# Move pass of a graph network: table rows looked up in SBUF beside gathers, and z products in row groups of TensorE

### Which function is being tuned?

```python
h = jax.nn.elu(h @ stn3_w + stn3_b)
t = h @ stn4_w + stn4_b                                   # [12500, 3]
new_pseudo = jnp.clip(pseudo + t[col] - t[row], 0.0, 1.0) # [200000, 3]
basis2, idx2 = spline_basis(new_pseudo)
...
z = jnp.einsum('ni,kio->nko', x, W).reshape(N * K, Fout)  # conv_w: [125, 32, 32]
gathered = z[col[:, None] * K + idx]
msg = jnp.einsum('es,eso->eo', basis, gathered)
```

### What does the change do?

The pass walks in rings of eight chunks. Of the eight tiles of a chunk five are still gathered. For the other three a node number is cut into its low seven bits and its block number. `prepare_by_source` writes these and the edges' own rows as bf16 in a new tensor `turns`, 14 numbers for each edge lane. SyncE loads a chunk's row of it into all 128 partitions (3,584 bytes in each). ScalarE builds the one-hots already transposed, `relu(1 - (x - partition)^2)`, and a second array `far` that is zero at the edge's block and huge elsewhere. TensorE adds `far` and the three bf16 parts of the table `look` (98 blocks by 3 values, 294 columns) in PSUM, and VectorE takes the minimum over the blocks. VectorE's one-hots, the transposes and their copies fall away.

For z, four blocks of nodes now lie in the four groups of 32 partitions. Each of ten parts of 480 columns is four float32 products, one in each row group, into four banks of PSUM. ScalarE copies two of the banks and VectorE the other two, and SyncE stores 960 KB for each part, in pieces of 1,920 bytes. Products and lookups each have one set of PSUM banks. `turn_quads` replaces `turn_blocks` ahead of the pass, and the weights are loaded four times, once into each row group.

```diff
 NEG = float(2.0 ** 100)
 KW = 2 * 25 * 3
 NZ = 2 * NI
-
+HIGH = 3
+LOW = CH - HIGH
+TURN = CH + 2 * HIGH
+
...
     dve.drain()
-def prepare_by_source(nc, k, rec, r1, r2):
+def prepare_by_source(nc, k, rec, r1, r2, turns):
     with Phase(nc, "pa") as ph:
...
         corners = ph.sb("corners", [P, PT, 2, 4])
         one = ph.sb("one", [P, 2, PIECE, R1["words"]])
         two = ph.sb("two", [P, 2, PIECE, R2["words"]])
+        turn = ph.sb("turn", [P, 2, PIECE, TURN], BF16)
+        col_i = ph.sb("col_i", [P, 3, PT], I32)
+        turn_rows = turns.rearrange("c (p t) -> c p t", t=TURN)
         loaded, computed, packed, stored = (
             [ph.sem(f"{n}{q}") for q in range(2)] for n in ("loaded", "computed", "packed", "stored"))
         rec3 = rec.rearrange("(c p t) w -> c p (t w)", p=P, t=CH)
...
                             dve.wait_ge(packed[0], i + 1)
                         else:
                             wait(dve, packed[1], i)
-                        wait(dve, stored[q], snap(dve, i * 32))
+                        wait(dve, stored[q], snap(dve, i * 48))
                         lo, col = r[:, q, :, 0], r[:, q, :, 1]
                         spline_cells(dve, r[:, q, :, 2:5], s)
...
                             dve.scalar_tensor_tensor(two[:, q, :, o:o + CH].bitcast(I32), by_chunk(col), rows, by_chunk(t[:, :]),
                                                      ALU.mult, ALU.add)
                         dve.tensor_copy(one[:, q, :, R1["col"]:R1["col"] + CH].bitcast(I32), by_chunk(col))
+                        dve.tensor_copy(col_i[:, 0, :], col)
+                        dve.drain()
+                        dve.tensor_scalar(col_i[:, 1, :], col_i[:, 0, :], P - 1, None, ALU.bitwise_and)
+                        dve.tensor_scalar(col_i[:, 2, :], col_i[:, 0, :], 7, None, ALU.logical_shift_right)
+                        dve.tensor_copy(turn[:, q, :, 0:CH], by_chunk(lo))
+                        dve.drain()
+                        for side in range(2):
+                            dve.tensor_copy(turn[:, q, :, CH + side * HIGH:CH + (side + 1) * HIGH],
+                                            by_chunk(col_i[:, 1 + side, :])[:, :, LOW:])
                         for dst, rr in ((one[:, q], R1), (two[:, q], R2)):
                             dve.tensor_copy(dst[:, :, rr["lo"]:rr["lo"] + CH], by_chunk(lo))
                             dve.tensor_copy(dst[:, :, rr["keep"]:rr["keep"] + CH], by_chunk(part(k["keep"], n, PT)))
...
                         act.wait_ge(packed[q], i + 1)
                         act.dma_start(piece_of(r1, n), one[:, q]).then_inc(stored[q], 16)
                         act.dma_start(piece_of(r2, n), two[:, q]).then_inc(stored[q], 16)
+                        act.dma_start(piece_of(turn_rows, n), turn[:, q]).then_inc(stored[q], 16)
                 looped(act, NC // PIECE // 2, body)
                 for q in range(2):
-                    act.wait_ge(stored[q], 32 * (NC // PIECE // 2))
+                    act.wait_ge(stored[q], 48 * (NC // PIECE // 2))
...
                 multiply(1, NB // G // 2 - 1)
...
+def turn_quads(nc, name, k, src, groups, dst):
     with Phase(nc, name) as ph:
         t_ps = [ph.ps(f"t{r}", [P, 512]) for r in range(2)]
+        transposed, moved = ph.sem("transposed"), ph.sem("moved")
+        rounds = [range(n, min(n + 4, groups)) for n in range(0, groups, 4)]
+        with nc.Block() as block:
+            @block.tensor
+            def _(pe):
+                for n, quads in enumerate(rounds):
+                    if n >= 2:
+                        pe.wait_ge(moved, n - 1)
+                    for g, b in enumerate(quads):
+                        ins = pe.transpose(t_ps[n % 2][:, g * P:(g + 1) * P], src[:, 4 * b:4 * b + 4, :].rearrange("p b f -> p (b f)"),
+                                           k["ident"][:, :])
+                    ins.then_inc(transposed, 1)
             @block.vector
             def _(dve):
+                for n, quads in enumerate(rounds):
+                    dve.wait_ge(transposed, n + 1)
+                    dve.tensor_copy(dst[:, quads.start * P:quads.stop * P], t_ps[n % 2][:, 0:len(quads) * P]).then_inc(moved, 1)
...
                 sp.wait_ge(stored, 16)
...
+def move_pass(nc, k, rec, r1, turns, table, look, spread, moved, turned_src, weights, z_table):
+    W, DEEP, PARTS = 4, 8, 10
+    PIECE_Z = weights.shape[1] // PARTS
+    KEPT = 5
+    QUADS = ((0, 1), (2,), (3,), (4,), (5, 6), (7,), (8,), (9,))
+    FAR = 2.0 ** 50
     with Phase(nc, "mv") as ph:
+        cols = ph.sb("cols", [P, DEEP, CH])
+        raw = ph.sb("raw", [P, DEEP, CH, WA])
+        tabs = ph.sb("tabs", [P, DEEP, CH, 3 * W], BF16)
+        turn = ph.sb("turn", [P, 4, P, TURN], BF16)
+        away = ph.sb("away", [P, P, CH + HIGH], BF16)
+        turned = ph.sb("turned", [P, 2, P, CH + HIGH], BF16)
+        far = ph.sb("far", [P, 2, P, HIGH], BF16)
+        far_part = ph.sb("far_part", [P, 1])
         own = ph.sb("own", [P, CH, W])
+        rows = ph.sb("rows", [P, 4, CH, W])
+        out = ph.sb("out", [P, 4, CH, 3])
         operand = ph.sb("operand", [P, 2, P])
+        z = [ph.sb(f"z{r}", [P, 4, PIECE_Z]) for r in range(KEPT)]
+        l_ps = ph.ps("l", [P, 512])
+        picks = ph.ps("picks", [P, HIGH, 512])
+        z_ps = ph.ps("z_ps", [P, 4, 512])
+        part_set = ph.sem("part_set")
+        picked = [ph.sem(f"picked{r}") for r in range(2)]
+        z_made, z_low, z_high, z_stored = ([ph.sem(f"{n}{g}") for g in range(PARTS)] for n in ("zm", "zl", "zh", "zs"))
+        loaded, gathered, turn_made, looked, finished, stored = (ph.ring(n, DEEP) for n in ("ld", "ga", "tu", "lo", "fi", "st"))
         rec3 = rec.rearrange("(c p t) w -> c p (t w)", p=P, t=CH)
         spread4 = spread.rearrange("(c t) (n w) -> c n t w", t=CH, w=3 * W)
+        z_quads = z_table.rearrange("(i g p m) f -> i p g (m f)", g=4, p=P, m=KW)
         with nc.Block() as block:
             @block.sync
             def _(sp):
                 def step(c, q, m):
+                    before, n4 = some_before(q, m, 4, DEEP)
                     wait(sp, finished[q], c(1, m - 1))
+                    wait(sp, turn_made[before], c(1, n4))
+                    n = chunk(c, q, m, DEEP)
+                    sp.dma_start(turn[:, q % 4].rearrange("p e t -> p (e t)"), at(turns, n).partition_broadcast(P)).then_inc(loaded[q], 16)
+                    sp.dma_start(cols[:, q, :], at(r1[:, :, R1["col"]:R1["col"] + CH], n)).then_inc(loaded[q], 16)
                     sp.dma_start(raw[:, q].rearrange("p t w -> p (t w)"), at(rec3, n)).then_inc(loaded[q], 16)
                     sp.dma_start(tabs[:, q], at(spread4, n)).then_inc(loaded[q], 16)
                 def store_z(c, q, m):
+                    for g in QUADS[q]:
+                        sp.wait_ge(z_low[g], c(1, m))
+                        sp.wait_ge(z_high[g], c(1, m))
+                        sp.dma_start(at(z_quads, c.i + (m - 1))[:, :, g * PIECE_Z:(g + 1) * PIECE_Z], z[g % KEPT][:, :, :]).then_inc(z_stored[g], 16)
+                def store(c, q, m):
+                    sp.wait_ge(finished[q], c(1, m))
+                    sp.dma_start(at(moved, chunk(c, q, m, DEEP)), out[:, q % 4].rearrange("p t w -> p (t w)")).then_inc(stored[q], 16)
+                stages(sp, [(0, step), (2, store_z), (4, store)], DEEP)
+                for q in range(DEEP):
+                    sp.wait_ge(stored[q], 16 * (NC // DEEP))
+                for g in range(PARTS):
+                    sp.wait_ge(z_stored[g], 16 * (NC // DEEP))
             @block.gpsimd
             def _(pool):
+                def gather(c, q, m):
+                    free, n = some_before(q, m, 4, DEEP)
+                    pool.wait_ge(loaded[q], c(64, m))
                     wait(pool, finished[free], c(1, n))
                     pool.nop(nofuse=True)
+                    for j in range(LOW):
+                        pool.indirect_dma_start(out=rows[:, q % 4, j, :], out_offset=None, in_=table,
+                                                in_offset=bass.IndirectOffsetOnAxis(ap=cols[:, q, j:j + 1].bitcast(I32), axis=0)
                                                 ).then_inc(gathered[q], 16)
+                stages(pool, [(0, gather)], DEEP)
+            @block.scalar
+            def _(act):
+                act.wait_ge(part_set, 1)
+                def make_turned(c, q, m):
+                    free, n = some_before(q, m, 2, DEEP)
+                    act.wait_ge(loaded[q], c(64, m))
+                    act.activation(away[:, :, :], turn[:, q % 4, :, 0:CH + HIGH], ACT.Square, bias=k["part"][:, :], scale=-1.0)
+                    act.drain()
+                    wait(act, looked[free], c(1, n))
+                    act.activation(turned[:, q % 2], away[:, :, :], ACT.Relu, bias=1.0, scale=-1.0)
+                    act.activation(far[0:NB, q % 2], turn[0:NB, q % 4, :, CH + HIGH:], ACT.Square, bias=far_part[0:NB, :], scale=-FAR)
```

(163 more changed lines are left out.)

6 lines of the change are left out of this document (removed).

### What does the profiler show before the change?

How to read it: one execution, slowest core, us unless ns; L and a number is a source line. 1 busy time by engine, 2 the same in 40 slices (tenths; PEclk the granted TensorE clock), 3 DMA queues, 4 the chain that set the end, 5 groups by cost and what they waited for, 6 DMA issues and landing times. The chain is left out here.

```text
span 21275.0 us, 251980 instructions
## 1 busy us (share of the span) xinstructions
PE 12297.5 (58%) x69532; PEld 9552.6 (45%) x69532; DVE 11748.7 (55%) x35444; ACT 3881.1 (18%) x7351; POOL 14161.7 (67%) x14282
## 2 busy tenths in 40 slices
PE   2222053899945555555379995555333328998464
PEld 1111053444435555555334443555333328888464
DVE  4555675555535555555322225777544437888575
ACT  0000074455510000000023331000000000000584
POOL 2777374577757777777357775777577766777573
PEclk8555597899977777777555556777655559999776
DMA  1000243456678888888454448999511122112674
GB/s 28 3 3 3 62 151 107 172 230 231 232 190 258 257 259 258 257 258 257 100 102 134 131 132 210 318 318 318 174 28 28 28 26 29 33 33 32 159 194 103
DMA packets 2174602, 3109.80 MB, mean 146 GB/s; under 512 B 1421362, under 2 KB 1660402, under 8 KB 2135986
## 3 DMA queue, kind: packets, MB, share of 16 engines
q0 software_dynamic: 645152, 1571.89, 27.1%
q1 hardware_dynamic: 1241170, 1214.97, 18.9%
q10 hardware_dynamic: 288192, 321.96, 4.4%
HBM read 1759.53 MB, written 1348.08 MB: 146 GB/s over the span
## 5 line engine op out<-in xcount | busy, mean ns | idle before, releaser
L1047 PE MATMUL c_sums<-c_rows,c_onehot 128*128 128x128 f32 x23296 | 3548.4, 327 | 3097.0 <-DVEq L1022 3097.0
L1047 PEld LDWEIGHTS c_sums<-c_rows,c_onehot 128*128 128x128 f32 x23296 | 3488.7, 243 | 3157.1 <-DVEq L1022 2441.1
L546 POOL DMA_INDIRECT rec_dst<-sbp_step_rec,sbp_row x1568 | 1501.3, 957 | 939.6 <-issue 481.7
L546 POOL DMA_INDIRECT rec_src<-sap_step_rec,sap_row x1568 | 1501.5, 958 | 862.1 <-issue 494.9
L1243 DVE TENSOR_TENSOR c_rows<-c_rows,c_weights 128x256 f32<-128x256 f32 x3328 | 1120.1, 411 | 1702.9 <-DMA c_rows<-z_even,c_recs 1702.9
L991 POOL DMA_INDIRECT c_rows<-z_odd,c_recs x1664 | 1574.7, 946 | 669.2 <-issue 505.5
L1674 POOL DMA_INDIRECT mx_rows<-q_table,mx_recs x1664 | 1575.6, 947 | 661.3 <-issue 490.0
L991 POOL DMA_INDIRECT c_rows<-z_conv,c_recs x1664 | 1579.4, 949 | 649.8 <-issue 491.5
L1558 POOL DMA_INDIRECT mv_rows<-t_table,mv_recs x1664 | 1579.7, 949 | 589.4 <-issue 504.8
L991 POOL DMA_INDIRECT p_rows<-h_table,p_recs x1664 | 1573.4, 946 | 575.3 <-issue 506.5
L991 POOL DMA_INDIRECT c_rows<-z_even,c_recs x1664 | 1576.6, 947 | 508.0 <-issue 508.0
(11 more groups left out here) (423 smaller groups left out, 20342.8 us busy)
## 6 DMA issues: line engine op xcount, KB each, us to landing
z_conv<-mv_z SPq DMA_DIRECT2D x104, 2400.0 KB
z_even<-sbp_product SPq DMA_DIRECT2D x294, 800.0 KB
z_odd<-sbp_product SPq DMA_DIRECT2D x196, 1200.0 KB
sums_pairs<-c_carried ACTq DMA_DIRECT2D x416, 512.0 KB, 4.8
sums_att<-at_carried SPq DMA_DIRECT2D x208, 528.0 KB, 3.0
sums_knots<-kn_carried SPq DMA_DIRECT2D x208, 504.0 KB, 2.8
at_lo_all<-lo_rows SPq DMA_DIRECT2D x208, 256.0 KB, 3.8
kept_rows<-mx_rows SPq DMA_DIRECT2D x208, 144.0 KB
```

What stands on the lines that cost most here:

```text
L546: pool.indirect_dma_start(out=rec, out_offset=bass.IndirectOffsetOnAxis(ap=row[:, q, j:j + 1], axis=0), in_=step_rec[:, q, j, :], in_offse ...
L1047: ins = pe.matmul(sums[out](q % 2, j), onehot[:, q % 2, j, :], rhs, start=a == 0, stop=a == len(operands) - 1)
```

### How fast was the old version?

| what | value |
|---|---|
| time, median of 3 (lowest to highest) | 21296.28 us (21265.57 to 21324.47) |
| time of the profiled execution | 21276.72 us |
| span in its trace | 21275.0 us |
| mean granted TensorE clock, share of full speed | 0.72 |
| busy share of the span: PE, VectorE, ScalarE, GpSimd | 58%, 55%, 18%, 67% |

### Did it help?

Change in run time: -3.7%.

The changed kernel takes 20510.96 us (median, 20491.88 to 20522.28) beside 21310.38 us for the kernel before on the same chip, a ratio of 0.9628 with a 95% interval of 0.9616 to 0.964: 799 us less. The profiled execution of the change has a span of 20499.3 us.

What follows compares the result with a forecast made beforehand. GpSimd's gathers bound the old pass; afterwards TensorE with VectorE was the tight path. A 7.8 us chunk saves 2.3 us times 208, about 480 us, less 20 us added: 20,820 us, 8 times in 10 between 20,520 and 21,180.

Steps and rivals of the forecast that it cites:

- What bounds the old pass: Move pass: GpSimd sets it, eight indirect DMAs taking 10.0 us a chunk; TensorE close behind, ten z passes taking 8.5 us.
- The freed time: Move pass: five gathers take 6.25 us, freeing 3.75 us a chunk, 780 us in all, only if the rest fits.
- TensorE's path with VectorE: Move pass: the tight path, since a lookup waits for the finish of the chunk before; likeliest mean 7.8 us a chunk.
- The z products: TensorE, move pass: a quad takes 1.6 us with full overlap, 4 us if only neighbouring passes overlap; 1.25 quads a chunk.
- The case with overlap of neighbours alone: z products on TensorE: only neighbouring passes overlap, a quad takes 4 us and the chunk about 9.4 us.
- The clock: TensorE, move pass: z passes priced at a granted clock of 0.50; lookup products about 3.5 us, small ones 0.4 us.
- The sum: Chunk of the move pass: lookup 3.5 plus 0.4 us, finish 1.2 plus 1.1 us; 7.2 us with full overlap.
- VectorE's finish: End of a chunk on VectorE: some 1.2 us for 882 elements, plus 1.1 us.
- ScalarE: Move pass: one-hots in three operations about 3.2 us a chunk, plus 1.2 us for z; it fits.
- DMA: Move pass: from 5 us a chunk to some 6 to 7 us, with fewer gathers, more broadcast and shorter store pieces.
- Preparation: Added loads and preparation: put at 20 us, an estimate without a row.
- The way to the other side: z products: float32 row groups do not overlap, quad 6.4 us, chunk 12 us, time about 21,700 us; slower 0.11.

### Why the prediction had the direction right and the size wrong

The main cause of the gain is that GpSimd issues three gathers fewer for each of 208 chunks, at 1.25 us each: 3 x 1.25 x 208 = 780 us. With all eight gathers put back and everything else of the change kept, the kernel took 21347.17 us, beside 21329.71 us for the kernel before. The pass itself went from 10.03 to 6.24 us a chunk, from 2,112 to 1,331 us between its first load and the first load of the next pass.

- **What bounds the old pass, right.** The prediction named GpSimd at 1.25 us a gather and TensorE close behind. With five gathers in the old pass and no lookups at all, the kernel fell only by 158 us to 21172.11 us, with TensorE busy for 900.00 of 900 us. The gathers could not pay without room on TensorE.
- **The freed time, right.** The prediction put the gathers' share at 780 us, "only if the rest fits". It fits: GpSimd waits for loads for 11.6 us in 900 and for nothing else that the profile names.
- **TensorE's path with VectorE, wrong, and this is the step that failed.** The prediction let lookup, finish (VectorE's steps that end a chunk) and z products set a chunk of 7.8 us, the likeliest mean between 7.2 us with full overlap of the row groups and 9.4 us with overlap of neighbouring passes only, and so gave back 300 us of the 780. The chunk takes 6.24 us, which is the five gathers alone. Three sizes were off.
  - The z products: a part of four products was put at 1.6 us or 4 us. It takes 1.98 us at a granted clock of 0.50 and 1.09 us at 1.00. The case with overlap of neighbours alone does not occur, and it had pulled the mean up. With the four products forced into one row group, the part takes 6.76 us at 0.50, the chunk 11.25 us and the kernel 21571.15 us, slower than before; without the overlap there is no room. The Trainium skill, "TensorE: Matmul & The Clock Gate", section "Measured speedup vs the span model", gives a measured speedup of 3.07 times for four row tiles of 32 rows and 512 columns. The traces here come near it, with 6.76 / 1.98 = 3.4 times for float32 and 480 columns.
  - The clock: all TensorE prices were read from the old pass, where the granted clock stood at 0.50. In the new pass its mean is 0.80. A lookup, priced at 3.9 us, takes 3.6 us in a place with the clock at 0.55 and 2.3 us with it at 1.00. The prediction held the half clock for the whole sum. From one lookup's first weight load to the next, the chunks of the middle 900 us take a mean of 6.6 us where the lookup ran at 0.45 to 0.55 (48 chunks), and 5.7 us where it ran at 0.95 or more (67 chunks), waits for gathers included. So most of the room comes from the overlap, 6.6 in place of 11.25 us at about the same clock, and the higher clock brings the chain below the gathers' 6.24 us. No run held the clock at 0.50 with the overlap, so this division is an estimate from these chunks.
  - The sum: the prediction's own terms for lookup and finish, 3.9 and 2.3 us, come to 6.2 us; the 7.2 us of its best case holds another 1.0 us that it does not work out. The chunks at the half clock, 6.6 us, had no need of that much. The last step is off too, by little: 21,296 less 480 plus 20 is 20,836 us and not 20,820 us.
- **VectorE's finish, right.** Put at 2.3 us, it takes 2.1 us in the timeline (the 882-element minimum 1.07 us, put at 1.2 us). The chain of lookup and finish exists, and TensorE waits 207.0 us in 900 for it, but at 2.3 to 3.6 us plus 2.1 us it stays under GpSimd's 6.24 us. With four gathers and lighter loads, the same chain still runs at 5.50 us a chunk.
- **ScalarE, right that it fits.** The three one-hot operations take 1.46 + 1.38 + 0.64 = 3.5 us, put at 3.2 us.
- **DMA, right that it does not bind, but with little to spare.** It was put at 6 to 7 us a chunk, below the 7.8 us forecast for the chunk. At 6.24 us a chunk the engines are 98% busy, so the upper end of that price would have bound the pass. With 7/8 of the broadcast load of `turns` left out, the share falls to 0.81 and the time stays at 20528.54 us. With only four gathers the loads do hold the pass up: lighter ones took the kernel from 20467.46 to 20363.15 us.
- **Preparation, right.** The next pass after the edge records starts 17.8 us later (2678.1 us instead of 2660.3 us, one execution of each); with all loads it was put at 20 us, without a row.
- **The way to the other side** was real in mechanism. The prediction's strongest way to a slower kernel was that the row groups do not overlap, put at 21,700 us; forced into one row group, the products made it 21571.15 us.

### What carries over to other kernels?

When an engine stands close behind the limit, price it after the change by what the change makes of it. Rows of TensorE taken at the lower clock level are the upper end of a cost; here the same work took 3.6 us at 0.55 and 2.3 us at 1.00, and 1.98 us at 0.50 and 1.09 us at 1.00. So both ends belong in the sum, with the next limit as the floor. When both ends lie near such a floor, here 6.24 us of gathers, the floor is the likeliest case. To see what a change of several parts lives on, take each part alone: here fewer gathers alone gave 158 us, the rest alone nothing, and both together 799 us.

### What did the runs show of the hardware that was not expected?

- Float32 products of 32 rows by 480 columns, two passes each, overlap in four row groups nearly in full: eight passes take 1.98 us at a granted clock of 0.50, where the two passes of one product took about 1.7 us in the kernel before (0.84 us each), and 1.09 us at 1.00.
- With PE busy for 1992.86 of 2,100 us, mostly in 32-row float32 passes, the granted clock stayed at 0.50 through the old pass; with PE busy for 643.24 of 900 us it was 0.80 in the new one. Higher busy time did not go with the higher clock here; what decides it was not tried.
- With five gathers GpSimd waited for loads for 11.6 us in 900 at a DMA share of 0.98 (285 GB/s) and for 8.2 us at 0.81; with four gathers, for 145.7 us at 1.01 (301 GB/s) and 104.2 us at 0.90. How full the DMA engines are does not by itself tell what the loads cost the pass.
